# A delta-rule stage with one sequence of pieces per engine, and three of its pieces rewritten

**Profile.** The page is one execution under the profiler, slowest core; times in us unless marked ns, Lnnn a source line. Parts: engine busy times, 40 slices in busy tenths (PEclk is TensorE's granted clock), DMA queues, the critical chain, the costliest instruction groups (busy, mean ns, idle before and its releaser), DMA issues. The chain is left out here.

```text
span 4388.3 us, 87460 instructions
## 1 busy us (share of the span) xinstructions
PE 3362.3 (77%) x36090; PEld 1558.9 (36%) x36160; DVE 2982.4 (68%) x4420; ACT 2298.6 (52%) x3864; POOL 1198.0 (27%) x974
## 2 busy tenths in 40 slices
PE   6999999897456565689878888879955566664799
PEld 1222222564112121156533333324535343544444
DVE  8889896776687877977633777746354776566543
ACT  3888887664543333256432566647543444341464
POOL 1000000453243433635522000101024564452000
PEclk7999999998766665789989999989975676665799
DMA  4101100000100101000044011110000000000000
GB/s 91 25 18 22 25 8 5 30 2 9 29 15 15 28 1 29 0 30 1 20 60 62 16 38 35 30 29 21 1 13 3 2 3 2 4 2 3 28 1 20
DMA packets 138484, 85.42 MB, mean 19 GB/s; under 512 B 94755, under 2 KB 109750, under 8 KB 137958
## 3 DMA queue, kind: packets, MB, share of 16 engines
q1 hardware_dynamic: 135336, 75.56, 8.1%
q0 software_dynamic: 2688, 4.20, 0.6%
q10 hardware_dynamic: 64, 0.07, 0.0%
HBM read 47.81 MB, written 18.60 MB: 15 GB/s over the span
## 5 line engine op out<-in xcount | busy, mean ns | idle before, releaser
L833 DVE TENSOR_REDUCE attn_peak_halves<-attn_ps 128x2 f32<-128x1024 f32 x512 | 601.6, 1219 | 62.8 <-PE attn_ps L664 55.2
L786 ACT ACTIVATE attn_weights<-attn_ps 128x512 f32<-128x512 f32 x1024 | 531.1, 601 | 105.5 <-PE attn_ps L692 105.5
L3359 POOL TENSOR_TENSOR delta_q<-delta_q,delta_weighted 128x512 f32<-128x512 f32 x240 | 361.1, 1534 | 357.5 <-ACT delta_weighted L3734 357.5
L1508 POOL TENSOR_TENSOR mamba_out_c<-mamba_states,mamba_c_rep 128x1024 f32<-128x1024 f32 x128 | 321.8, 2514 | 481.9 <-DVE mamba_states L1572 469.6
L1342 PE MATMUL mamba_ps<-mamba_stack,mamba_spread 96*128 96x512 bf16 x512 | 205.5, 520 | 285.6 <-DVE mamba_driven L1566 140.1
L2690 DVE TENSOR_REDUCE sparse_peak<-sparse_ps 128x4 f32<-128x1024 f32 x256 | 309.3, 1223 | 134.2 <-PE sparse_ps L2320 132.7
L1089 POOL TENSOR_TENSOR moe_hidden<-moe_exact,moe_hidden 128x512 f16<-128x512 f32 x256 | 297.1, 1164 | 341.5 <-ACT moe_hidden L1073 333.0
L142 PE MATMUL moe_ps<-moe_xT_halves,moe_w_halves 128*128 128x512 f16 x1536 | 363.7, 384 | 9.6 <-DVE moe_w_halves L1106 5.9
L2550 ACT ACTIVATE sparse_weights<-sparse_ps 128x512 f32<-128x512 f32 (+1 forms) x512 | 272.0, 585 | 176.9 <-PE sparse_ps L2387 89.3
L692 PE MATMUL attn_ps<-attn_q_stack,attn_k_stack 50*128 50x512 f16 x1024 | 321.4, 386 | 35.1 <-DMA attn_q_stack<-attn_peak_rows 8.7
L142 PE MATMUL ffn_ps<-ffn_layers,ffn_h_halves 128*128 128x512 f16 x1536 | 334.4, 379 | 3.6 <-ACT ffn_gate L2919 3.6
(11 more groups left out here) (478 smaller groups left out, 6534.1 us busy)
## 6 DMA issues: line engine op xcount, KB each, us to landing
mamba_stack<-mamba_parts SPq DMA_DIRECT2D x96, 128.0 KB, 2.4
sparse_factor<-sp_factor SPq DMA_DIRECT2D x24, 256.0 KB, 3.7
sp_halves<-sparse_parts SPq DMA_DIRECT2D x8, 512.0 KB, 2.9
ffn_h<-in_h SPq DMA_DIRECT2D x4, 1024.0 KB, 7.6
attn_q_stack<-attn_halves SPq DMA_DIRECT2D x96, 32.0 KB
attn_k_stack<-attn_halves SPq DMA_DIRECT2D x96, 32.0 KB
attn_halves<-attn_hp SPq DMA_DIRECT2D x8, 384.0 KB, 3.3
attn_q_stack<-attn_peak_rows SPq DMA_DIRECT2D x128, 2.0 KB
```

Source lines behind the costliest of these rows:

```text
L786: act.activation(weights[:, at % 2, h, :], use.slot, ACT.Exp).then_inc(*key_act.one())
L833: dve.tensor_reduce(peak_halves[:, turn % PEAKS, keys, at:at + 2], use.slot, AX_X, ALU.max).then_inc(*score_dve.one())
L1508: pool.tensor_tensor(out_c[:, n % 6, :], states[:, n % 3, :], c_rep[:, b % 2, :], ALU.mult).then_inc(*product_made.one())
L3359: pool.tensor_tensor(so_far, so_far, weighted[:, half, :], ALU.add).then_inc(*long_added.one())
```

**Timings so far.**

- median of 3 runs: 4397.01 us (4395.3 to 4409.93)
- profiled execution: 4390.06 us, span 4388.3 us
- mean granted TensorE clock: 0.834 of full speed
- busy over the span: PE 77%, VectorE 68%, ScalarE 52%, GpSimd 27%

**Reference program.**

```python
q = silu(conv4(x @ Wq.T)); k = silu(conv4(x @ Wk.T)); v = silu(conv4(x @ Wv.T))   # causal, depthwise
beta = sigmoid(x @ Wb.T)
delta_out = delta_rule_chunkwise(q, k, v, beta)    # l2-normed q, k; chunks of 32; S carried from chunk to chunk
firs = [conv(v, f) for f in (fir3, fir7, fir15, fir31)]
branches = stack(firs + [v, delta_out])            # 6 branches
stats = mean(abs(branches), -1)
logits = gelu([x, stats] @ W1.T + b1) @ W2.T + b2 + alpha * stats
probs = softmax(logits / temp) * 0.95;  probs[..., -1] += 0.05
o = einsum('pbthd,bthp->bthd', branches, probs)
o = o * rsqrt(mean(o * o, -1) + 1e-5) * o_norm_w;  return o @ Wo.T
```

**Change tried.** The planner now takes each piece apart by engine, starts a part when its own engine and inputs are free, and keeps one sequence per engine. It models PSUM banks as full or empty, a port shared by VectorE and GpSimd, and ScalarE's table loads; some costs and needs between pieces are altered. The waits are counted from the engines' own sequences. `raw` is gone: ScalarE writes the last tap straight from PSUM and VectorE adds the other three from PSUM. The products of a token lie with the six branches innermost and are summed by one reduction. The first mask of the inverse is taken from PSUM with a combined mask, instead of from the masked copy.

```diff
+    "raw": [("pe", 2.3), ("act", 1.1), ("dve", 4.0)], ...
+    "scale": [("pool port", 4.6), ("dve port", 2.6)], ...
 ...
-        chains.append([("raw", b, n) for n in range(3)] + [("beta", b)] + [("conv", b, k) for k in range(1, TAPS)]
-                      + [("silu", b), ("sums", b), ("spread", b, 1), ("spread", b, 0), ("scale", b)])
+        chains.append([("raw", b, n) for n in RAW_ORDER] + [("silu", b), ("sums", b), ("spread", b, 1), ("spread", b, 0)])
+        chains.append([("beta", b)])
+        chains.append([("scale", b)])
 ...
+        ready.sort(key=lambda one: (one[0] - URGENCY * to_end[one[2]], one[1]))
 ...
+        begin, which, piece, part, filled = chosen
+        names, cost = PIECE_COST[piece[0]][part]
+        engine = names.split()[0]
+        if engine == "act" and TABLE.get(piece[0], table) != table:
+            table, cost = TABLE[piece[0]], cost + TABLE_LOAD
+        for one in names.split():
+            free[one] = begin + cost
+        order[engine].append(piece)
 ...
-                for piece, *at in order:
+                for piece, *at in order["act"]:
 ...
+                    act.activation(out, use.slot, ACT.Copy, scale=conv_w[:, n, TAPS - 1:TAPS]).then_inc(*first_taps.one())
 ...
-                        for n in (1, 0, 2):
-                            made = dve.tensor_scalar(outs[n], raw[:, n, 0:T], conv_w[:, n, 0:1], None, ALU.mult)
 ...
-                        made = dve.scalar_tensor_tensor(outs[n], raw[:, n, k:k + T], conv_w[:, n, k:k + 1], outs[n],
-                                                        ALU.mult, ALU.add)
+                    for k in range(TAPS - 1):
+                        by = TAPS - 1 - k
+                        made = dve.scalar_tensor_tensor(out[:, by:], use.slot[:, 0:T - by], conv_w[:, n, k:k + 1],
+                                                        out[:, by:], ALU.mult, ALU.add)
 ...
+                    dve.tensor_tensor(t1, slot[:, :, :, 0:KC], mask(LEVELS + 2), ALU.mult)
 ...
-                    settle(dve.tensor_tensor(t1, at, mask(2), ALU.mult))
 ...
-                    settle(dve.tensor_tensor(product[:, 0:3, :], product[:, 0:3, :], product[:, 3:6, :], ALU.add))
-                    settle(dve.tensor_tensor(product[:, 0, :], product[:, 0, :], product[:, 1, :], ALU.add))
 ...
-                    dve.tensor_tensor(o[:, t, :], product[:, 0, :], product[:, 2, :], ALU.add).then_inc(*combined.one())
+                    dve.tensor_reduce(o[:, t, :], product[:], AX_X, ALU.add).then_inc(*combined.one())
```

More of the change, by code:

```diff
@@ L3048 @@
 STAT_ORDER = [4, 0, 1, 2, 3, 5]
+RAW_ORDER = [1, 0, 2]
 PIECE_COST = {
[L3052 to L3066, removed]
+    "moments": [("dve", 1.25)], "norm_root": [("act", 0.5)], "apply": [("dve", 1.1)], "features": [("pe", 0.8), ("act", 0.6)],
+    "raw": [("pe", 2.3), ("act", 1.1), ("dve", 4.0)], "beta": [("pe", 2.3), ("act", 1.2)], "silu": [("act", 5.2)],
@@ new lines @@
+    "sums": [("pe", 5.8), ("act", 0.3), ("dve", 0.6)], "spread": [("pe", 2.7), ("act", 1.2)],
+    "scale": [("pool port", 4.6), ("dve port", 2.6)], "temper": [("act", 4.5), ("dve", 0.7)],
+    "heads": [("pe", 1.4), ("act", 1.7)], "cross": [("pe", 1.1), ("dve", 2.3)],
+    "level": [("pe", 0.9), ("dve", 0.45)], "grow": [("pe", 1.15), ("dve", 0.9)],
+    "uw": [("pe", 1.9), ("act", 0.8)], "keep": [("pe", 3.0), ("dve", 0.9), ("act", 0.45)],
+    "step": [("pe", 0.33), ("dve", 0.2)], "tap": [("dve port", 1.3)], "long_tap": [("act", 1.4), ("pool port", 2.6)],
@@ new lines @@
+    "ruled": [("pe", 1.8), ("dve", 0.7)], "stat": [("act", 0.63), ("pe", 1.5)], "stat_end": [("act", 0.7)],
+    "hidden": [("pe", 4.2), ("act", 1.4)], "logits": [("pe", 2.8), ("dve", 0.9), ("act", 0.35)], "mix": [("dve", 1.4)],
+    "token": [("pe", 1.2), ("dve", 2.1)], "square": [("act", 0.65)], "root": [("dve", 0.7), ("act", 0.35)],
+    "o_scale": [("dve", 1.0)], "turn": [("pe", 0.8), ("act", 0.6)], "out": [("pe", 1.4), ("dve", 0.7)]}
+HOP, URGENCY = 0.12, 0.006
+BANKS_OF = {"features": 1, "beta": 2, "sums": 1, "spread": 2, "heads": 2, "uw": 2, "step": 1, "ruled": 1,
@@ L3077, in delta_chains @@
                        ("features", 2 * b), ("features", 2 * b + 1)])
-        chains.append([("raw", b, n) for n in range(3)] + [("beta", b)] + [("conv", b, k) for k in range(1, TAPS)]
-                      + [("silu", b), ("sums", b), ("spread", b, 1), ("spread", b, 0), ("scale", b)])
-        needs["raw", b, 0] += [("features", 2 * b + 1)]
+        chains.append([("raw", b, n) for n in RAW_ORDER] + [("silu", b), ("sums", b), ("spread", b, 1), ("spread", b, 0)])
+        chains.append([("beta", b)])
+        chains.append([("scale", b)])
+        needs["scale", b] += [("spread", b, 0), ("beta", b)]
+        needs["raw", b, RAW_ORDER[0]] += [("features", 2 * b + 1)]
+        needs["beta", b] += [("raw", b, RAW_ORDER[-1])]
         if b:
-            needs["raw", b, 0] += [("scale", b - 1)]
-            needs["moments", b, 0] += [("raw", 0, 2) if b == 1 else ("features", 2 * b - 1)]
+            needs["raw", b, RAW_ORDER[0]] += [("silu", b - 1)]
+            needs["silu", b] += [("scale", b - 1)]
+            needs["moments", b, 0] += [("raw", 0, RAW_ORDER[-1]) if b == 1 else ("features", 2 * b - 1)]
         if b >= 2:
-            needs["beta", b] += keeps(b - 2)
+            needs["raw", b, RAW_ORDER[0]] += keeps(b - 2)
         if b >= 3:
-            needs["conv", b, 1] += [("token", b - 3, 1, TPC - 1)]
+            needs["raw", b, RAW_ORDER[0]] += [("token", b - 3, 1, TPC - 1)]
         for way in range(2):
@@ L3123, in delta_chains @@
         if no:
-            needs[first] += [("mix",) + before]
+            needs[first] += [("stat_end",) + before]
             needs["stat_end", b, half] += [("logits",) + before]
@@ L3127, in delta_chains, with ways_to_end @@
     return chains, needs
-def in_order():
-    chains, needs = delta_chains()
+def ways_to_end(chains, needs):
     then, to_end = defaultdict(list), {}
@@ L3140, in in_order @@
             then[other].append(piece)
-    def way_to_end(piece):
-        open_pieces = [piece]
+    for chain in chains:
+        open_pieces = [chain[0]]
         while open_pieces:
@@ L3152, in way_to_end, with in_order, banks_for @@
                     [to_end[after] for after in then[last]], default=0.0)
[L3154 to L3159, removed]
+    return to_end
+def in_order():
+    chains, needs = delta_chains()
+    to_end = ways_to_end(chains, needs)
+    free, full, ended = Counter(), set(), {}
+    order, taken = {engine: [] for engine in ENGINES}, {}
+    heads, begun_parts = [0] * len(chains), {}
+    def banks_for(piece, reserved):
+        empty = [i for i in range(len(SHARED)) if i not in full]
@@ L3160, in banks_for @@
         if piece[0] in ("cross", "keep"):
-            return list(range(4))
+            return list(range(4)) if empty[:4] == list(range(4)) else None
+        if piece[0] == "raw":
+            return next(([i, i + 1] for i in (4, 0, 2) if i in empty and i + 1 in empty and not (reserved and i < 4)), None)
         if piece[0] == "stat":
-            return [4 + (bank_free[5] < bank_free[4])] if piece[3] == 0 else []
-        return sorted((i for i in range(len(SHARED)) if i not in held), key=lambda i: bank_free[i])[:BANKS_OF.get(piece[0], 0)]
@@ L3166, in run @@
[L3166 to L3173, removed]
+            return [] if piece[3] else next(([i] for i in (5, 4) if i in empty), None)
+        usable = [i for i in reversed(empty) if i >= 4 or not reserved]
@@ L3175, in in_order @@
+        count = BANKS_OF.get(piece[0], 0)
+        return usable[:count] if len(usable) >= count else None
+    releases, table = [], None
     while any(at < len(chain) for at, chain in zip(heads, chains)):
-        best = None
+        ready = []
         for which, chain in enumerate(chains):
[L3178 to L3188, removed]
@@ L3189, in in_order @@
-        _, which, piece, ready, filled = best
-        _, ended[piece] = run(piece, ready, free, filled)
-        heads[which] += 1
[L3192 to L3201, removed]
+            if heads[which] < len(chain):
+                piece = chain[heads[which]]
+                part, since = begun_parts.get(piece, (0, None))
+                needed = needs[piece] + (chain[heads[which] - 1:heads[which]] if heads[which] else [])
+                if since is None:
+                    if any(other not in ended for other in needed):
+                        continue
+                    since = max([ended[other] for other in needed], default=0.0)
+                busy = PIECE_COST[piece[0]][part][0].split()
+                ready.append((max([since + HOP] + [free[one] for one in busy]), which, piece, part))
@@ new lines, in in_order @@
+        ready.sort(key=lambda one: (one[0] - URGENCY * to_end[one[2]], one[1]))
+        awaited = [(begin, to_end[piece]) for begin, _, piece, _ in ready if piece[0] in ("cross", "keep") and piece not in taken]
+        chosen = None
```

(167 more changed lines are left out.)

22 lines of the change are left out of this document (14 added, 8 removed).

**After the run.** New time over old: 0.9743, so faster.

The kernel takes 4286.17 us (median of 4 runs, 4284.56 to 4296.4) against 4400.66 us of the kernel before, timed again beside it: a ratio of 0.9743 (95% interval 0.9719 to 0.9766), 114.5 us less. The profiled executions lie 105.5 us apart (spans 4388.3 and 4282.8 us).

A forecast was written before the change was run, and what follows sets the result against it. The prediction took the long filter, held up in ScalarE's queue, to span most of the delta stage: 127 us from it plus 15 us from cheaper pieces, less 22 us for new waits, gives 120 us, to 4277 us, likely 4195 to 4350.

The forecast's parts named there:

- The sum: Whole kernel: 127 us from the filter plus 15 us, less 22 us for new waits, 120 us saved, to 4277 us.
- the long filter sets the pace of the delta stage: Delta stage, ScalarE scaling and GpSimd adding: from 6.06 to 5 us per tap over 120 taps, giving back 127 us.
- Which queue: Delta stage: ScalarE's queue stood behind pieces lacking operands under one shared sequence; GpSimd idled 357.5 us, not all expected back.
- The way to the other side: Fixed sequences put long pieces ahead of ScalarE's taps: 6.3 us a tap, filter adds 29 us, about 4411 us; slower 0.07.
- The cheaper pieces: VectorE in the delta stage: 72 us less work, mostly beside the filter; 15 us counted, for start and last tokens.
- The convolution: VectorE: 12 multiplications go (12 us) and 36 accumulations fall from 1.78 to about 1.3 us (another 17 us).
- The token sums: VectorE: three additions per token (2.31 us) become one reduction of about 0.95 us, saving 43 us over 32 tokens.
- the 22 us set aside for new waits: Whole kernel: 22 us taken off the 142 us of savings for new waits, leaving 120 us.
- The range: Whole kernel: 4277 us predicted, likely between 4195 and 4350; chance of faster by over 0.3% 0.88.

**Why the prediction held, and which step did not.**

- **The sum.** 4277 us were forecast, 120 us less; measured are 4286.17 us, 114.5 us less than the kernel before. That the total came so near is luck, since its largest term was built on a wrong picture.
- **The step that failed: the long filter sets the pace of the delta stage, and its span is the time to be won.** The 31-tap filter, which ScalarE scales and GpSimd adds, was to go from 6.06 us per tap to 5, or 127 us for 120 taps. The trace has 5.30 us per tap, 91.9 us, so the term was too large by 35 us. More than its size was wrong: with every other tap left out, and the order of all pieces kept, the kernel after takes 4282.19 us, its delta stage 819.5 us as with all taps, and the filter still spans 630.6 of its 635.4 us. In the kernel before, half the filter still spans 681.8 of 727.3 us. The filter is interleaved with the other pieces in ScalarE's queue and ends when they let it; GpSimd's 357.5 us of waiting for scalings were not the time to be won. Its work did matter before the change: with half of it the kernel before was 52 us faster. VectorE's work fell by 57.9 us there, 18.1 us of it in the taps of the short filters: such a tap took 1.28 us with no GpSimd instruction beside it and 2.07 us at the mean of those that had one, and with half of the long filter 23 instead of 43 of these 88 taps had one.
- **What set the pace in its place, as far as the runs show.** PE's work in the stage hardly moved, 540.18 to 552.89 us, while its idle time fell from 383.2 to 266.6 us; of that, the waits put down to VectorE fell from 232 to 146 us. The largest group of them, for VectorE inside the chain of state steps (a small product on PE, then an update on VectorE), went from 107.5 to 43.1 us. Before, PE's next piece was often the next step (61 of the 81 waits in this group came right after a step), and taps of short filters, of 2.17 us at around 3442 us of the trace, stood ahead of the update on VectorE. That PE's queue is the path is read from these waits; no run changes PE's work or the hops alone. VectorE's load is not the path in the new order: with 50.1 us of it taken away, the kernel after takes 4282.45 us instead of 4286.17, though in the trace its stage is 15.2 us shorter.
- **The main cause: the order in which each engine issues its pieces.** When the new plan, with pieces and costs unchanged, is issued as one sequence for all engines, the kernel takes 4409.0 us: nothing of the gain is left. A single sequence that the old planner makes for the new pieces, costs and needs is better, at 4335.21 us. Undone part by part, in this one order: the new pieces in the plan of before bring 34 us (4368.45 against 4402.29 us); the altered costs and needs, with the planner of before, bring the ratio from 0.9924 to 0.9847, about 34 us; separate sequences and the planner that makes them bring it to 0.9743, about 46 us. Costs, needs and sequences act only through the plan, that is the order and the PSUM banks handed out along it, so about 80 of the 114 us come from the plan. Which part is the largest is not shown, as the last two are each uncertain by about 13 us and the first by 10. No run parts the separate sequences from the new planner's model of banks, port and tables, nor the costs from the needs.
- **Which queue.** The prediction said that ScalarE's queue stood behind pieces whose operands were not ready, because all engines share one sequence. Shared order does cost such waits, but by the wait lists the queue that counts is PE's, and before the change what it waited for was mostly VectorE (232 of 383 us). In the run with one sequence for all engines PE waits 81.9 us for state steps and 65.2 us for the absolute values from ScalarE.
- **The way to the other side.** The fear was that the fixed sequences space the taps out to 6.3 us and the kernel takes 4411 us. It did not come about (5.30 us per tap); issued as one sequence the same plan came to 6.14 us per tap and 4409.0 us.
- **The cheaper pieces.** Forecast were 72 us of VectorE work, of which 15 on the path. The convolution gave 28.6 us (74.8 to 46.2), as forecast (29): its additions now take 1.28 us, beside a GpSimd instruction or not. The token sums gave 27.0 us instead of 43: the reduction takes the forecast 0.95 us (plain scaling of the 678 ns for 512 elements, which the forecast named, would have given 1.02), but the multiplication that writes branches innermost went from 549 to 845 ns. The first mask, not counted in the 72, went from 13.1 to 6.6 us. With token sums and mask put back, the kernel after takes 4301.16 us, 15 us more (9 by the ratios, whose intervals overlap); with the plan of before, all pieces together bring 34 us, not 15. For the 22 us set aside for new waits, the trace shows a start of the stage that is 7.2 us longer; no run ties it to a wait.
- **The range.** The errors went both ways: the filter's term too large, the pieces' share on the path too small. So the total is no proof of the path that it was summed along.

**What to carry to other kernels.**

A stream that is busy over most of a stage and waits often need not be its path: halve its work, and see whether its span shrinks. If the span stays, look at an engine whose work stays the same while its idle time shrinks with the stage, here PE, and ask which piece stands ahead of its releaser in the other queue. A plan for several engines is better judged with its own planner: the same plan flattened into one sequence lost more (123 us) than the plan that the old planner made for one sequence (49 us).

**What the runs showed of the hardware.**

- A VectorE multiply-and-add of 128 x 1021 to 1023 elements with one operand in PSUM and one in SBUF took 1.27 to 1.29 us, with a GpSimd instruction beside it or not. With both in SBUF (128 x 1024, the convolution before) it took 1695 to 1780 ns at the mean of each form: 1.27 to 1.29 us for the 18 of 36 that had no GpSimd instruction beside them, 1.81 to 2.29 us for the others. The Trainium skill, "SBUF — State Buffer", section "SBUF: two separate sides", says that a VectorE operation with two SBUF inputs and a GpSimd operation that reads SBUF lock each other out of a shared port pair. The traces agree: 1.28 us against up to 2.29.
- A VectorE multiplication of 128 x 384 that writes fp32 elements 24 bytes apart took 845 ns; writing contiguously, with the old token sums and first mask put back into the kernel after, it took 548 ns. The Trainium skill, "SBUF — State Buffer", section "Door 1: The DMA port swizzle", says that SBUF has lines of 16 bytes and that each access which goes on to a new line pays a penalty. The traces agree in direction: the spread-out writes cost 297 ns more for 384 elements, 0.77 ns each; no run varies the distance to show that the lines are the reason.
- The reduction over the six innermost elements took 953 ns for 768 elements, hardly varying (952 to 954 ns).
